# Matmuls of constants ahead of five waits of TensorE in a four-engine transformer kernel

## The chip, the cores and the metric

The kernel runs on 1 core of one Trainium2 chip. The metric is the device time of one execution in microseconds. Three runs of the kernel before took 8233.64, 8234.31 and 8241.72 us; the median, 8234.31 us, is what the change is compared with. The engines are named as the profile names them: PE is TensorE, PEld its weight loads, DVE is VectorE, ACT is ScalarE, POOL is GpSimd, SP is SyncE.

## The reference, cut to what matters

64 images of 224x224 are cut into 196 patches each; with two class tokens there are 198 tokens of width 128. The work for one batch of images, in float32:

```python
h = patches @ conv_w + pos                      # tower, 4 layers:
for i in range(4):
    y = layernorm(h); q, k, v = split(y @ qkv_w[i] + qkv_b[i])      # 8 heads of 16
    h = h + softmax(q @ k.T * scale) @ v @ proj_w[i] + proj_b[i]
    h = h + gelu(layernorm(h) @ fc1_w[i] + fc1_b[i]) @ fc2_w[i] + fc2_b[i]
h = concat(cls_tok, layernorm(h))
h = h + decayed_softmax_attention(layernorm(h), Wq, Wk, Wv)           # retention
h = h + mixture(layernorm(h), 8 experts, hidden 512, top 2)           # moe 0
h = h + decayed_linear_attention(layernorm(h), 4 heads)               # linear
h = h + mixture(layernorm(h), 8 experts, hidden 256, top 2)           # moe 1
```

Every expert is computed for every token; the gates of the six experts that were not chosen are zero.

## The kernel before

The activations lie transposed, channels on the 128 partitions and tokens along the free dimension. A group is 2 images, 396 columns (`NC`). Two groups, A and B, go through the same program side by side, each with its own SBUF tiles (`hA`, `hB`, ...) and its own four PSUM banks (`psA`, `psB`). A hardware loop of 8 iterations (`ITERS`) holds two rounds of both groups: 16 rounds in all, 32 passes of a group, 64 images.

The order of the work is written out by a planner ahead of time. `stream()` lists the steps of one group with an estimated duration and the steps each follows; `merged()` interleaves the lists of the two groups into one order per engine, by those estimates. Each engine then runs its order strictly one after the other. A step waits for semaphores (`pe.wait_ge(...)`) and raises one when it is done, so a wait at the head of TensorE's queue also holds back all work of the other group that stands behind it. The change does not touch the planner, so the order of the steps stays as it is.

The steps of a layer that matter here, with their lines:

- `stat` (L735): a matmul with the matrix of 1/128 over the squares gives mean squares; ACT takes logarithm and exponential in PSUM (L980, L982), DVE scales into `z` (L1117).
- `qk` (L743): four products of `z` with `wqk`, 128x396 each. ACT reads the first two as `q` (L986) and the last two as eight heads of keys (L996); DVE rounds and splits `q` (L1125, L1127) and makes the low parts of the keys (L1136). `v` (L752) reuses bank 0 once the first `q` has been read.
- `smax` (L767): for each of 8 heads the scores, of which only the row maxima are wanted; DVE takes them from PSUM (L1144), 8 times. `max_rows` (L776) turns the maxima, and DVE makes with them the shifted `q` (L1160, the semaphore `q_aug`).
- `st` (L791, L793): the scores again, transposed, 16 steps of four matmuls in float32r into banks 0 and 1 by turns; ACT exponentiates each (L1013) into a ring of six tiles. A step waits for the exponential two steps earlier. `av` (L805), `headsum` (L814) and `proj` (L820) follow.
- `fc1` (L827), gelu on ACT (L1030, with a load of its table before and of the logarithm's table after), `fc2` (L832).
- In a mixture: `gate` (L907) gives 8 logits per token; DVE finds the top two and makes the weights in a chain of some twenty small instructions (`top`, `gates`, to L1236); `gateT` (L928) turns them, ACT reads them (L1071), and `spread` (L922) repeats an expert's row over all partitions. `up` (L915) and `down` (L938) are the experts' products.

A matmul of float32 operands is two instructions in the trace, one of float32r or bfloat16 is one. `identb` is the identity and `expertb` the eight selection matrices of the experts, ones and zeros; both are bfloat16, written before the loop and only read in it.

Of the kernel before, what the change touches and what calls it, by code (L numbers as in the profile page):

```python
# [27 lines left out]
NC = NB * TOK  # L28
# [361 lines left out]
def tower_kernel(nc, x, conv_w, pos_t, vecs, w_qk, w_v, w_v_pad, w_p, w_fc1, w_fc2, w_ret, w_lin, coef, gates, gate_b,  # L390
# [4 lines left out]
    with ExitStack() as ctx:  # L395
# [24 lines left out]
        identb = sb("identb", [D, D], BF16)  # L420
# [4 lines left out]
        expertb = sb("expertb", [D, E, D], BF16)  # L425
# [15 lines left out]
        for g in range(NG):  # L441
            G = Group()
# [263 lines left out]
        def bank(G, k):  # L706
            return G.ps[:, k, 0:NC]

        with nc.Fori(0, ITERS) as it:
            with nc.Block() as block:  # L710

                @block.tensor
                def _(pe):
                    for g, (engine, op, i, _, _, kind, n, rnd, counts) in ORDER:
# [24 lines left out]
                            pe.matmul(bank(G, 1), center[:, :], G.h[:, :], start=True, stop=True).then_inc(S["cen_psum"], 1)  # L739
                        elif op == "qk":  # L740
                            w = wqk[:, n, i, :] if kind == "qkv" else wret[:, i, :] if kind == "retention" else wlin[:, i, :]
                            pe.wait_ge(S["z"], at["z"])
                            pe.matmul(bank(G, i), w, G.z[:, :], start=True, stop=True).then_inc(S["qk_psum"], 1)  # L743
                        elif op == "v":
# [9 lines left out]
                            mm.then_inc(S["v_psum"], 1)  # L754
                        elif op == "smax" and kind == "qkv":

                            pe.wait_ge(S["k"], at["k"] + i + 1)
                            pe.wait_ge(S["q_parts"], at["q_parts"] + 1 + i // 4)
                            pe.wait_ge(S["v"], at["v"] + 1)
# [19 lines left out]
                        elif op == "st" and kind == "attn":  # L779
# [2 lines left out]

                            grp, rest = divmod(i, 4 * NB)
                            b, j = divmod(rest, 4)
                            pe.wait_ge(S["q_aug"], at["q_aug"])
                            if i >= 2:
                                pe.wait_ge(S["exp"], at["exp"] + i - 1)
# [35 lines left out]
                                mm.then_inc(S["proj_psum"], 1)  # L823
                        elif op == "fc1":
                            b, f = divmod(i, 2)
                            pe.wait_ge(S["z"], at["z"] - (NB - 1 - b))
                            pe.matmul(piece(G, 0, b, f), fc1[:, n, f * D:(f + 1) * D], G.z[:, image(b)],  # L827
                                      start=True, stop=True).then_inc(S["fc1_psum"], 1)
# [32 lines left out]
                        elif op in ("av", "probsum") and kind == "retention":  # L861
                            pe.wait_ge(S["exp"], at["exp"] + NB)
                            for b in range(NB):
                                for kt in range(2):
                                    w = G.vr[:, 2 * b + kt, :] if op == "av" else ones[0:TT, :]
                                    mm = pe.matmul(G.ps[:, 0 if op == "av" else 1, b * TOK:(b + 1) * TOK], w,
                                                   G.p[0:TT, b, kt * TOK:(kt + 1) * TOK], start=(kt == 0), stop=(kt == 1))
                            mm.then_inc(S["av_psum" if op == "av" else "sum_psum"], 1)
                        elif op == "norm":

                            pe.wait_ge(S["sq"], at["sq"] + i + 1)
                            if i == 1:
                                pe.wait_ge(S["floor"], at["floor"] + 1)
                            pe.matmul(bank(G, 3), ones[:, :], G.sq, start=True, stop=True).then_inc(S["stat_psum"], 1)
                        elif op == "st" and kind == "linear":
                            b, first = i // 2, 2 * (i % 2)
                            place = 2 if i == 1 else 0
                            pe.wait_ge(S["q"], at["q"] + 1)
                            pe.wait_ge(S["k"], at["k"] + 1)
                            if i == 1:  # L880
                                pe.wait_ge(S["v"], at["v"] + 1)
                            if i >= 2:
                                pe.wait_ge(S["decayed"], at["decayed"] + 2 * i - 3)
                            for kt in range(2):
                                for j in range(2):
                                    r = slice(32 * (first + j), 32 * (first + j) + 32)
                                    mm = pe.matmul(G.ps[0:TT, place + j, kt * TOK:(kt + 1) * TOK],
                                                   G.k[r, 0, b * TOK + kt * TT:b * TOK + (kt + 1) * TT],
                                                   G.q[r, 0, b * TOK:(b + 1) * TOK], start=True, stop=True)
                            mm.then_inc(S["st_psum"], 1)  # L890
                        elif op == "av" and kind == "linear":
                            pe.wait_ge(S["v"], at["v"] + 1)
                            pe.wait_ge(S["decayed"], at["decayed"] + 2 * (i + 1))
                            for kt in range(2):
                                for j in range(LH):
                                    mm = pe.matmul(G.ps[32 * j:32 * j + 32, 2, i * TOK:(i + 1) * TOK],
                                                   G.vr[:, 2 * i + kt, 32 * j:32 * j + 32],
                                                   G.p[0:TT, LH * i + j, kt * TOK:(kt + 1) * TOK],
                                                   start=(kt == 0), stop=(kt == 1))
                            mm.then_inc(S["av_psum"], 1)  # L900
                        elif op == "proj" and kind == "linear":
                            pe.wait_ge(S["o"], at["o"] + 1)
                            pe.matmul(bank(G, 3), wob[:, :], G.q[:, 1, :], start=True, stop=True).then_inc(S["proj_psum"], 1)
                        elif op == "gate":
                            pe.wait_ge(S["z"], at["z"])
                            for u in range(U):
                                mm = pe.matmul(G.ps[0:TT, 3, u * E:(u + 1) * E], src[:, u * TT:(u + 1) * TT], wg[:, n, :],  # L907
                                               start=True, stop=True)
                            mm.then_inc(S["gate_psum"], 1)
                        elif op == "up":  # L910

                            r = i + i // ft
                            if r >= 2:
                                pe.wait_ge(S["up_read"], at["up_read"] + r - 1)
                            pe.matmul(bank(G, r % 2), w1[n][:, i, :], src[:, :], start=True, stop=True)\  # L915
                                .then_inc(S["up_psum"], 1)
                        elif op == "spread":

                            r = i * (ft + 1) + ft
                            pe.wait_ge(S["gateT"], at["gateT"] + 1)  # L920
                            pe.wait_ge(S["up_read"], at["up_read"] + r - 1)
                            pe.matmul(bank(G, r % 2), expertb[:, i, :], G.ct[:, :], start=True, stop=True)\  # L922
                                .then_inc(S["up_psum"], 1)
                        elif op == "gateT":

                            pe.wait_ge(S["parts"], at["parts"] + 1)
                            for u in range(U):
                                mm = pe.matmul(G.ps[:, 3, u * TT:(u + 1) * TT], G.cc[:, u, :],  # L928
                                               identb[0:TT, 0:TT], start=True, stop=True)
                            mm.then_inc(S["gateT_psum"], 1)  # L930
                        elif op == "down":
                            e, f = divmod(i, ft)
                            pe.wait_ge(S["up_read"], at["up_read"] + i + e + 1)
                            if f == 0 and e == 1:
                                pe.wait_ge(S["gateT"], at["gateT"] + 1)
                            if f == 0 and e >= 2:
                                pe.wait_ge(S["term"], at["term"] + e - 1)
                            pe.matmul(bank(G, 2 + e % 2), w2[n][:, i, :], G.hid[:, i % 4, :], start=(f == 0),  # L938
                                      stop=(f == ft - 1)).then_inc(S["down"], 1)
                        elif op == "out_turn":  # L940
                            pe.wait_ge(S["h"], at["h"] + 1)
                            for u in range(U):
                                mm = pe.transpose(G.ps[0:TT, 0, u * D:(u + 1) * D], G.h[:, u * TT:(u + 1) * TT], ident[:, :])
                            mm.then_inc(S["out_psum"], 1)
                        else:
                            raise ValueError(op)
# [444 lines left out]
```

## Time and profile before

| | |
|---|---|
| median of the three runs | 8234.31 us |
| the profiled execution's own time | 8228.7 us |
| its span, first to last instruction | 8227.0 us |
| PE busy | 7087.5 us, 86% |
| ACT busy | 5332.9 us, 65% |
| DVE busy | 3991.0 us, 49% |
| mean granted TensorE clock | 0.938 of full speed |

Full speed of TensorE's clock is 2.4 GHz, and half of it, 1.2 GHz, is the other level that the records show. The span is the time between the first and the last instruction of the profiled execution. An iteration of the hardware loop takes 1010 us. A group of instructions is shown with its count, its busy time, the mean of one, and the time for which its engine was idle just before it.

### The profile page before, as it was taken

What the parts mean: (1) busy time and instruction counts of PE and PEld (TensorE: products, weight loads), DVE (VectorE), ACT (ScalarE), POOL (GpSimd) and SP (SyncE); (2) the same over time, 40 slices, a digit from 0 to 9 for tenths busy, and PEclk for the clock granted to TensorE, in tenths of its full rate; (3) what the DMA queues carried; (4) which work ended last, traced back from release to release, by engine and by line L of the source; (5) the groups of instructions that cost most, each with busy time, mean ns of one, the idle gap of its engine ahead of it and who ended that gap; (6) DMA issues with size and microseconds to landing.
All of it is one profiled execution on the core that took longest, in us unless ns stands there. A gap on an engine that the chain in (4) does not pass through costs nothing. (4 is left out here: it accounts for less than half of the span.)

```text
span 8227.0 us, 118712 instructions
## 1 busy us (share of the span) xinstructions
PE 7087.5 (86%) x42852; PEld 4972.1 (60%) x42852; DVE 3991.0 (49%) x8532; ACT 5332.9 (65%) x11248; POOL 279.9 (3%) x204
## 2 busy tenths in 40 slices
PE   4898888989889898898988989889898898978889
PEld 3656656566565665656556565665656656566565
DVE  3535446363453635536355463544535446354553
ACT  1766747667576675757757576575765757657576
POOL 1000000000000000000000000000000000000000
PEclk9999989999899998999989999899998999989999
DMA  3010020100202002020020201102010020200202
GB/s 82 1 20 7 1 26 1 23 3 1 26 1 24 2 1 26 1 25 1 1 26 1 25 1 11 15 1 25 1 21 6 1 25 1 24 2 1 25 1 25
DMA packets 115863, 105.66 MB, mean 13 GB/s; under 512 B 8020, under 2 KB 113760, under 8 KB 114624
## 3 DMA queue, kind: packets, MB, share of 16 engines
q1 hardware_dynamic: 102240, 91.19, 8.8%
q8 instruction: 375, 6.14, 0.3%
q10 hardware_dynamic: 13024, 6.49, 0.3%
q14 instruction: 224, 1.84, 0.1%
HBM read 91.17 MB, written 6.49 MB: 12 GB/s over the span
## 5 line engine op out<-in xcount | busy, mean ns | idle before, releaser
L791 PE MATMUL psB<-q_partsB,keysB 128*99 128x198 f32 x2048 | 529.5, 299 | 224.9 <-ACT workB L1013 192.4
L1013 ACT ACTIVATE workA<-psA 99x396 f32<-99x396 f32 x1024 | 483.6, 499 | 359.1 <-PE psA L793 354.7
L791 PE MATMUL psA<-q_partsA,keysA 128*99 128x198 f32 x2048 | 535.1, 302 | 199.4 <-ACT workA L1013 176.2
L1066 ACT ACTIVATE workB<-psB,vec 128x396 f32<-128x396 f32 x768 | 452.0, 591 | 379.1 <-PE psB L915 372.7
L938 PE MATMUL psA<-workA,w 128*128 128x396 f32 x1536 | 645.2, 506 | 0.0
L938 PE MATMUL psB<-workB,w 128*128 128x396 f32 x1536 | 635.0, 499 | 0.0
L1066 ACT ACTIVATE workA<-psA,vec 128x396 f32<-128x396 f32 x768 | 440.2, 590 | 296.2 <-PE psA L915 293.9
L1013 ACT ACTIVATE workB<-psB 99x396 f32<-99x396 f32 x1024 | 483.3, 501 | 136.7 <-PE psB L793 132.0
L791 PEld LDWEIGHTS psA<-q_partsA,keysA 128*99 128x99 f32 x2048 | 388.1, 190 | 280.8 <-issue 239.7
L791 PEld LDWEIGHTS psB<-q_partsB,keysB 128*99 128x99 f32 x2048 | 351.1, 171 | 314.4 <-issue 253.9
L1144 DVE TENSOR_REDUCE negmB<-psB 99x4 f32<-99x788 f32 x512 | 485.9, 974 | 81.3 <-PE psB L767 77.8
L1144 DVE TENSOR_REDUCE negmA<-psA 99x4 f32<-99x788 f32 x512 | 479.2, 973 | 80.4 <-PE psA L767 78.2
L793 PE MATMUL psA<-q_partsA,keysA 128*99 128x198 f32 x2048 | 490.9, 281 | 0.0
L915 PE MATMUL psB<-workB,w 128*128 128x396 f32 x1024 | 427.7, 502 | 34.4 <-ACT workB L1066 34.4
L793 PE MATMUL psB<-q_partsB,keysB 128*99 128x198 f32 x2048 | 455.6, 263 | 0.0
L915 PE MATMUL psA<-workA,w 128*128 128x396 f32 x1024 | 449.5, 525 | 1.0
L1243 DVE SCALAR_TENSOR_TENSOR workA<-psA,vec,qA 128x396 f32<-128x396 f32 x224 | 140.9, 629 | 613.6 <-PE psA L938 613.6
L938 PEld LDWEIGHTS psA<-workA,w 128*128 128x128 f32 x1536 | 295.8, 195 | 214.1 <-issue 33.8
L938 PEld LDWEIGHTS psB<-workB,w 128*128 128x128 f32 x1536 | 293.7, 192 | 213.3 <-issue 9.4
L767 PE MATMUL psA<-keysA,q_partsA 128*99 128x198 f32 x2048 | 331.1, 296 | 77.7 <-ACT vaA L1001 49.6
L793 PEld LDWEIGHTS psA<-q_partsA,keysA 128*99 128x99 f32 x2048 | 393.1, 192 | 0.7
L1243 DVE SCALAR_TENSOR_TENSOR workB<-psB,vec,qB 128x396 f32<-128x396 f32 x224 | 141.0, 629 | 485.8 <-PE psB L938 484.7
(374 smaller groups left out, 15636.6 us busy)
## 6 DMA issues: line engine op xcount, KB each, us to landing
arenaA<-in_x SPq DMA_DIRECT2D x204, 189.0 KB, 10.0
arenaB<-in_x SPq DMA_DIRECT2D x204, 189.0 KB, 9.6
w<-in_m_w SPq DMA_DIRECT2D x2, 2048.0 KB
out<-workA ACTq DMA_DIRECT2D x16, 198.0 KB
out<-workB ACTq DMA_DIRECT2D x16, 198.0 KB
w<-in_m_w SPq DMA_DIRECT2D x2, 1024.0 KB
wqk<-in_w_qk SPq DMA_DIRECT2D x1, 1024.0 KB
fc<-in_w_fc SPq DMA_DIRECT2D x2, 512.0 KB
```

The lines of the kernel that those rows point to most:

```text
L767: mm = pe.matmul(G.ps[0:TT, (i * NB + b) % 4, qt * TOK:(qt + 1) * TOK], G.q_parts[:, i // 4, b * TOK + qt * TT:b * TOK + (qt + 1) * TT], G ...
L791: pe.matmul(o, G.k_high[:, 4 * grp + j, keys_of], G.q_parts[:, grp, b * TOK:(b + 1) * TOK], start=True, stop=False)
L793: mm = pe.matmul(o, G.k_low[:, 4 * grp + j, keys_of], G.q_parts[:, 2 + grp, b * TOK:(b + 1) * TOK], start=False, stop=True)
L915: pe.matmul(bank(G, r % 2), w1[n][:, i, :], src[:, :], start=True, stop=True)\
L938: pe.matmul(bank(G, 2 + e % 2), w2[n][:, i, :], G.hid[:, i % 4, :], start=(f == 0), stop=(f == ft - 1)).then_inc(S["down"], 1)
L1013: act.activation(G.ring[0:TT, i % RING, :], G.ps[0:TT, i % 2, 0:2 * TOK], ACT.Exp, scale=HD ** -0.5).then_inc(S["exp"], 1)
L1066: act.activation(G.hid[:, i % 4, :], bank(G, r % 2), ACT.Gelu_apprx_tanh if n == 0 else ACT.Relu, bias=v("m0_b1" if n == 0 else "m1_b1", i ...
L1144: dve.tensor_reduce(G.negm[:, i], src, X, ALU.max, negate=True).then_inc(S["max"], 1)
L1243: dve.scalar_tensor_tensor(out=G.acc if i == 0 else G.sq, in0=bank(G, 2 + i % 2), scalar=v("m0_b2" if n == 0 else "m1_b2", i), in1=G.cb[:, ...
```

## The change

A helper `keep_warm(pe, G, k, times)` issues `times` matmuls with `identb` as weights and the first 396 columns of `expertb` as the moving operand, into bank `k` of the group. They wait for nothing, raise no semaphore, and nobody reads what they write. It is called ahead of the waits of five steps, once per step and group: 3 matmuls into bank 3 before `qk`, 6 into bank 1 before the first `smax` (behind a wait that the two `q` have been read from banks 0 and 1), 5 into bank 2 before the first `st`, 3 into bank 3 before the first `fc1`, and 6 into bank 2 before `gateT`. In a layer that is 17 for a group, in a mixture 6.

```diff
+        busy = expertb[:, :, :].rearrange("p e d -> p (e d)")[:, 0:NC]
+
+        def keep_warm(pe, G, k, times):
+
+            for _ in range(times):
+                pe.matmul(bank(G, k), identb[:, :], busy, start=True, stop=True)
...
                             w = wqk[:, n, i, :] if kind == "qkv" else wret[:, i, :] if kind == "retention" else wlin[:, i, :]
+                            if kind == "qkv" and i == 0:
+                                keep_warm(pe, G, 3, 3)
                             pe.wait_ge(S["z"], at["z"])
...
                         elif op == "smax" and kind == "qkv":
 
+                            if i == 0:
+                                pe.wait_ge(S["q"], at["q"] + 2)
+                                keep_warm(pe, G, 1, 6)
                             pe.wait_ge(S["k"], at["k"] + i + 1)
...
                             b, j = divmod(rest, 4)
+                            if i == 0:
+                                keep_warm(pe, G, 2, 5)
                             pe.wait_ge(S["q_aug"], at["q_aug"])
...
                             b, f = divmod(i, 2)
+                            if i == 0:
+                                keep_warm(pe, G, 3, 3)
                             pe.wait_ge(S["z"], at["z"] - (NB - 1 - b))
...
                         elif op == "gateT":
 
+                            keep_warm(pe, G, 2, 6)
                             pe.wait_ge(S["parts"], at["parts"] + 1)
```

## Rows read from the trace of the kernel before

**Rows 1.** The page: span, busy times, and the granted clock in 40 slices

```profile
span 8227.0 us, 118712 instructions
...
PE 7087.5 (86%) x42852; PEld 4972.1 (60%) x42852; DVE 3991.0 (49%) x8532; ACT 5332.9 (65%) x11248; POOL 279.9 (3%) x204
...
PEclk9999989999899998999989999899998999989999
```

**Rows 2.** Groups by line: count | busy us, mean ns | idle before, who ended it

```profile
L791 PE MATMUL psB<-q_partsB,keysB 128*99 128x198 f32 x2048 | 529.5, 299 | 224.9 <-ACT workB L1013 192.4 <-DVE q_partsB L1160 32.5
...
L767 PE MATMUL psA<-keysA,q_partsA 128*99 128x198 f32 x2048 | 331.1, 296 | 77.7 <-ACT vaA L1001 49.6 <-DVE negmA L1144 21.0 <-DVE q_partsA L1127 5.0
...
L743 PE MATMUL psA<-zA,wqk 128*128 128x396 f32 x512 | 185.1, 505 | 0.0
...
L827 PE MATMUL psA<-zA,fc 128*128 128x198 f32 x512 | 109.0, 336 | 0.0
...
L928 PE MATMUL psA<-identb,ccA 99*128 99x99 bf16 x128 | 13.5, 241 | 32.8 <-DVE ccA L1236 32.8
...
L928 PE MATMUL psB<-identb,ccB 99*128 99x99 bf16 x128 | 11.1, 209 | 12.8 <-DVE ccB L1236 12.8
```

**Rows 3.** Chain of waits through a layer of the last iteration: start, us, what

```profile
7400.34 2.17 PE psB L743 x6
...
7402.54 0.58 ACT keysB L996
...
7408.66 0.46 PE psA L791
...
7433.52 2.01 PE psA L743 x6
```

**Rows 4.** PE's timeline in a mixture, and the weight loads of L922

```profile
2645.01 0.33 PE L922 MATMUL psB<-ctB,expertb 128*128 128x396 bf16 x1
2645.18 0.83 PE L915 MATMUL psB<-zB,w 128*128 128x396 f32 x2
...
L922 PEld LDWEIGHTS psA<-ctA,expertb 128*128 128x128 bf16 x256 | 26.0, 102 | 68.0 <-issue 31.4 <-ACT ctA L1071 11.8
```

**Rows 5.** Stretches: length, busy of PE, PEld, DVE, ACT, POOL, clock, DMA, GB/s

```profile
1308.80:1312.20 3.40, 1.03 (x10) 0.89 (x10) 3.24 (x6) 3.27 (x8) 0.00 (x0) 1.00 0.00 0
1312.20:1315.60 3.40, 3.40 (x18) 3.02 (x16) 2.46 (x4) 1.84 (x6) 0.00 (x0) 0.50 0.00 0
1339.50:1342.90 3.40, 1.69 (x22) 0.95 (x18) 3.24 (x6) 3.25 (x7) 0.00 (x0) 1.00 0.00 0
2254.30:2257.70 3.40, 1.11 (x20) 0.60 (x12) 3.24 (x6) 3.27 (x7) 0.00 (x0) 1.00 0.00 0
2616.10:2619.50 3.40, 0.99 (x9) 0.60 (x8) 2.58 (x12) 0.66 (x2) 0.00 (x0) 1.00 1.16 122
2619.50:2622.90 3.40, 3.40 (x7) 1.78 (x6) 0.00 (x0) 0.94 (x2) 0.00 (x0) 0.50 1.16 122
```

**Rows 6.** Stretches: the same layer in two iterations, twice

```profile
656.71:721.36 64.65, 56.66 (x403) 44.74 (x402) 39.68 (x69) 38.56 (x87) 12.70 (x11) 0.89 0.01 4
1670.78:1733.84 63.06, 55.20 (x404) 43.73 (x402) 39.87 (x69) 38.55 (x87) 12.90 (x11) 0.92 0.02 4
785.81:851.47 65.66, 55.55 (x450) 44.11 (x449) 40.27 (x72) 48.82 (x115) 0.00 (x0) 0.92 0.01 1
1797.96:1862.80 64.84, 54.59 (x449) 43.27 (x449) 40.16 (x72) 48.78 (x115) 0.00 (x0) 0.95 0.00 1
```

**Rows 7.** PE's timeline in a layer: start, us, line, [idle before, releaser]

```profile
1308.59 0.58 PE L767 MATMUL psA<-keysA,q_partsA 128*99 128x198 f32 x4 [0.93 <-ACT vaA L1001]
1311.54 0.31 PE L791 MATMUL psB<-q_partsB,keysB 128*99 128x198 f32 x1 [2.37 <-ACT workB L1013]
...
1323.50 0.60 PE L735 MATMUL psB<-workB,meanm 128*128 128x198 f32 x2
1324.17 0.33 PE L791 MATMUL psA<-q_partsA,keysA 128*99 128x198 f32 x1
...
1343.31 0.46 PE L791 MATMUL psA<-q_partsA,keysA 128*99 128x198 f32 x1 [2.01 <-ACT workA L1013]
```

## The prediction, made before the result was known

> **What bounds the kernel now.** I read the page first. PE is busy for 86% of the span, ACT for 65%, DVE for 49%, and the granted clock reads 8 or 9 tenths in the slices, never 10 [rows 1]. So PE is the busiest engine, it loses something to its clock, and 14% of the span is idle time that a matmul could use without harm. The mean clock of 0.938 means that 8227 x (1 - 0.938) x 2 = 1020 us, a good eighth of the span, ran at 1.2 GHz. Next the groups by line, for the idle time ahead of each of the five places [rows 2]. Then the chain of waits, to see which steps set the end. In a layer it hands over several times: `qk` on PE, the reading of the keys on ACT, an exponential, a stretch of `st` and `smax` on PE, the maxima and the shifted `q`, exponentials and gelu on ACT, then PE again until the next `qk` [rows 3]. Neither engine bounds the layer alone; what matters is whether an added matmul stands on a PE piece of that chain. Last the stretches and the timeline, for what PE did before its clock fell.
>
> **How the clock behaves here.** From 1308.8 to 1312.2 PE was busy for 1.03 us out of 3.4, at clock 1.00; the 3.4 us after that ran at 0.50 [rows 5]. The same follows on the stretches from 1339.5 (1.69 us busy by modelled ends), 2254.3 (1.11 us) and 2616.1 (0.99 us) [rows 5]. So the clock fell behind stretches in which PE was mostly idle, and work placed in them may keep it up.
>
> What does that save? The same layer, in an iteration with more of it and in one with less, took 64.65 us at clock 0.89 and 63.06 at 0.92, that is 14.2 and 10.1 us at half speed, so 1.59 us for 4.1; and 65.66 at 0.92 against 64.84 at 0.95, 0.82 us for 4.0 [rows 6]. The clocks are rounded, so this is 0.2 to 0.4 us per us, or 0.7 to 1.3 us for a slow stretch as rows 5 cut them (3.4 us); I take 1.0. The most it can be is half of its PE work, 3.4 / 2 = 1.7 us. In the second mixture PE was busy throughout the slow stretch and DVE not at all [rows 5]; there I take 1.3.
>
> **What one added matmul costs.** The nearest operation is `spread`: bfloat16, 128x396. It is written down with 0.33 us, but the next matmul starts 0.17 us after it [rows 4]; the rest is the pipeline's drain. So a filler takes 0.165 us of PE's issue at full clock and twice that at half clock, and an idle time in brackets is some 0.17 us longer for issue than it reads. There are 4 x 17 + 2 x 6 = 80 fillers for a group in a pass, 32 passes, 2560 in all: 422 us of PE time at full clock. What matters is how much of this finds idle time.
>
> The weight load of `spread` takes 0.102 us and, judging by the 0.17 us to the next start, is hidden behind matmuls [rows 4]. The Trainium skill (TensorE: Matmul & The Clock Gate, section "Part 3: Packing small matmuls — row/col tiling") says that weight loads overlap running matmuls only if they go to other rows of the array; these use all rows. By that rule a filler would cost 0.27 us, and the 46 fillers per round that I find on the path below would add 16 x 46 x 0.1 = 74 us, for some 8330 us. The row above speaks against it.
>
> **The five places, per round of both groups (16 rounds).**
>
> `qk`, 3 fillers, 0.495 us. For group A the idle time before the line is 0.0 in all its 512 instructions [rows 2], and the chain goes through both groups' `qk`, from PE into ACT's reading of the keys [rows 3]. Nothing hides it. Group B's first layer waits for its `z` in one round of two and is covered there; elsewhere I allow for gaps of some hundredths: 7.5 of the 8 sites at 0.46 us, 3.5 us. The bound above is 8 x 0.495 = 4.0 us, the one below 0, if a later wait swallowed it all; the chain speaks against that.
>
> First `smax`, 6 fillers, 0.99 us. In group A's later layers the idle time is 0.93 us, 1.1 us for issue [rows 7]: covered. Where the place is tight (group A in the second layer, group B from the second on) PE next runs into an idle 2.0 to 2.4 us, waiting for an exponential that ACT makes only after the keys [rows 7]; the overrun of 0.7 to 0.9 us comes out of that, and DVE is busy for 3.24 of the 3.4 us in such stretches with the low keys [rows 5], so the maxima do not start later. 0.1 us. If that cover were gone it would be about 3 us.
>
> First `st`, 5 fillers, 0.825 us. The idle time before it that ended with the shifted `q` is 32.5 us for group B [rows 2], over the 48 waits of its later three layers, 0.68 each and 0.85 for issue: just covered. In group A's third and fourth layers the wait is not there: the `stat` before ends at 1324.10, for issue 0.17 us earlier, and `st` follows at 1324.17 [rows 7], which leaves 0.24 us and an overrun of 0.6. It delays the second `stat` behind it, for which ACT waits; I put 0.4 us on the path for each. Group A's second layer runs partly at half clock, 0.6 to 1.9 us, taken as 1.0; group B's first layer, with no gap, 0.5. Together 0.8 + 1.0 + 0.5 = 2.3 us; bounds 1 and 4.
>
> First `fc1`, 3 fillers, 0.495 us, 8 sites. Idle before it 0.0 [rows 2], but gelu stands behind its table's load on ACT, and PE's work of that time waits there anyway. 0; if that cover fails, 8 x 0.48 = 3.9 us.
>
> `gateT`, 6 fillers. Group A's idle time is 32.8 us and group B's 12.8 us [rows 2], each half of its 32 passes' worth: group A in the second mixture (1.8 us each) and group B in the first (0.8) are covered. The other two stand in a stretch where PE is never idle: 0.99 us for B; for A, which begins at half clock, 1.3 us. 2.3 us.
>
> Costs: 3.5 + 0.1 + 2.3 + 0 + 2.3 = 8.2 us per round, 131 us in all.
>
> **What the clock gives back.** The fillers of `smax` land in the stretch from 1339.5 (group B, three layers a round) and from 2254.3 (group A's second layer), those of `gateT` in that from 2616.1. Each takes about 1 us out of the idle time there. With the clock kept up: 3 x 1.0 + 1.0 + 1.3 = 5.3 us. In group A's third and fourth layers the filler ends before the `smax` of 1308.59, and the 2.37 us of idle behind it stay [rows 7]; I count 4 in 10 of these two, 0.8 us. In the first layer, where the clock falls both before `smax` and before `st`, 0.75 us. Together 6.85 us, 110 us in all. New slow stretches elsewhere are as likely as others that go by chance, so 0.
>
> Sum: 131 - 110 = 21 us slower than the profiled execution's 8228.7 us. The median stands 5.6 us above that execution, so 8234.3 + 21 = 8255 us.
>
> **Rivals.**
>
> The clock pays more. If a slow stretch costs its full half of PE work, 1.4 us, and the falls at 1312.2 go too, eight in a round are gone: 8 x 1.4 = 11.2 against 8.2 us, 16 x 3.0 = 48 us faster, 8186 us. It decides at 8.2 / 6.6 = 1.2 us for a stretch with the number of stretches as I count it (3 + 1 + 1 + 0.8 + 0.75), still inside what [rows 6] give. For it: in the slow stretch after 1312.2 PE was busy for all of 3.4 us while ACT and DVE had room [rows 5]. Against it: both pairs of [rows 6] say less on average, and DVE's eight maxima follow soon behind. The Trainium skill (TensorE: Matmul & The Clock Gate, section "Part 1: The HAM clock gate") holds that throttled is the default and activity releases it; by that rule the fillers help, and the stretches of rows 5 go the same way.
>
> The delays add up. If the overruns before `fc1` and `st` are on the path in full, 3.9 + 1.7 us per round more: 90 us, 8345 us. For it: neither has idle time before it. Against it: ACT's table loads around gelu.
>
> The change does not do what it says. If matmuls of constants do not hold the clock, or only move the idle stretch, the costs stay alone: 8234 + 131 = 8365 us. Nothing in this trace shows either: no filler has run in it.
>
> **How the numbers follow.** My forecast has 0.38, the clock's rival 0.36, the delays 0.14, the change without effect 0.12. The forecast's own range is 8225 to 8290 us. 0.2% is 16 us, about what a measurement of this kernel can tell from no change. Of the forecast's 0.38, 0.03 lies below that band, 0.16 within and 0.19 above; of the rival's 0.36, 0.35 is faster and 0.01 within; the other two are slower, less 0.01. So faster 0.38, same 0.18, slower 0.44. The range leaves out most of the last case above and some of the clock's rival below: 8165 to 8345 us.
>
> **What would show it.** In the profile of the changed kernel, the mean clock should rise from 0.938 to about 0.96 (6.6 of some 19 slow stretches a round, 1020 us / 16 / 3.4). The fillers should show 0.17 us apart. The stretch after the first `smax` of group B should stand at clock 1.00 in the later layers, and the one after group A's second `gateT` too, while the one after group A's third `smax` should still fall often. `qk` and the tight `gateT` should start later by the fillers' length. The layers should last within 1 us of 64.8. If the mean clock stays below 0.945, the gain was wrong; if it rises as said and the layers still grow by over 2 us, the costs before `fc1` or `st` were; if the layers shrink, a slow stretch cost more than 1.0 us.

## The result, and the profile after

The changed kernel took 8250.79 us (median of 20 runs) against 8231.64 us for the kernel before (20 runs): ratio 1.0025, 95% interval 1.0018 to 1.0032. It is slower by some 20 us, near the 21 us of the forecast, but two of the sum's terms were off and cancelled, as the experiments show.

From the page of the changed kernel, the busy time of each engine:

```profile
PE 7369.4 (89%) x45412; PEld 5111.5 (62%) x45412; DVE 3985.0 (48%) x8532; ACT 5337.2 (65%) x11248; POOL 279.8 (3%) x204
```

And from its view by core, the span and the mean granted clock:

```profile
core 0: 8249.4 us, clock 0.958
```

Against [rows 1] PE has 2560 matmuls more and is busy for 282 us more, DVE and ACT are as before, and the clock rose from 0.938 to 0.958: the time at half speed went from 8227 x 0.062 x 2 = 1020 us to 8249.4 x 0.042 x 2 = 693 us. So the change did what it says: some 327 us of half speed are gone, and yet the kernel is slower.

Groups by line in the changed kernel (count | busy us, mean ns | idle before it, who ended it). L805 was L791, L779 was L767, L945 was L928; L714 is the helper:

```profile
L805 PE MATMUL psB<-q_partsB,keysB 128*99 128x198 f32 x2048 | 525.7, 298 | 151.3 <-ACT workB L1030 151.3
...
L779 PE MATMUL psA<-keysA,q_partsA 128*99 128x198 f32 x2048 | 324.6, 292 | 35.9 <-DVE negmA L1161 21.6 <-ACT vaA L1018 11.9
...
L714 PE MATMUL psA<-expertb,identb 128*128 128x396 bf16 x1280 | 284.1, 352 | 0.0
...
L945 PE MATMUL psB<-identb,ccB 99*128 99x99 bf16 x128 | 10.9, 207 | 0.0
```

The fillers took idle time at three places: ahead of `st` 225 became 151 us and the wait for the shifted `q` is gone, ahead of `smax` 78 became 36, ahead of `gateT` of group B 12.8 became 0 [rows 2]. Ahead of `gateT` of group A 32.8 became 16.8. Ahead of `qk` of group A there was none to take, and there is none now.

Where did the time go? Each round was cut at group A's second `qk` product of each layer, at its convolution and at its two `gate` steps, and the pieces averaged over the eight iterations and both rounds (us; half speed: time at half clock):

| piece | change of its length | change of its time at half speed |
|---|---|---|
| convolution, to layer one | +0.76 | +0.8 |
| layer one | -0.67 | -7.4 |
| layer two | -0.03 | -6.4 |
| layer three | -0.17 | -3.8 |
| layer four, retention, to the first gate | -0.73 | -4.2 |
| first mixture, to the second gate | +2.79 | +3.7 |
| second mixture, to the next convolution | -0.58 | -3.4 |
| sum, times 16 rounds | +1.37, 22 us | |

The layers got shorter by 1.6 us a round together, and one piece took it all back: the first mixture, the only one besides the convolution whose clock was lower than before.

Stretches of the changed kernel (length, busy of PE, PEld, DVE, ACT, POOL, clock, DMA, GB/s). First group B's first `smax` in a third layer and what followed, then group A's idle time and what followed, then the second `gateT` of group A, then an idle time in the first mixture and what followed:

```profile
3860.60:3864.00 3.40, 2.18 (x22) 1.95 (x20) 3.22 (x5) 2.95 (x8) 0.00 (x0) 1.00 0.00 0
3864.00:3867.40 3.40, 3.24 (x39) 2.57 (x38) 3.37 (x5) 1.78 (x6) 0.00 (x0) 1.00 0.00 0
...
3826.50:3829.90 3.40, 1.04 (x8) 0.63 (x7) 3.24 (x6) 3.25 (x7) 0.00 (x0) 1.00 0.00 0
3829.90:3833.30 3.40, 3.40 (x19) 3.36 (x20) 2.50 (x4) 1.89 (x6) 0.00 (x0) 0.50 0.00 0
...
4126.80:4130.20 3.40, 2.28 (x18) 1.19 (x18) 3.04 (x15) 1.01 (x3) 0.00 (x0) 1.00 1.16 128
4130.20:4133.60 3.40, 3.23 (x14) 1.75 (x18) 0.32 (x2) 1.82 (x5) 0.00 (x0) 1.00 1.18 128
...
4082.40:4085.80 3.40, 1.25 (x5) 0.59 (x4) 0.86 (x2) 3.34 (x6) 0.00 (x0) 1.00 0.00 0
4085.90:4089.30 3.40, 3.40 (x6) 1.67 (x5) 0.18 (x1) 1.18 (x2) 0.00 (x0) 0.50 0.00 0
```

The stretches from 3860.6 and 4126.8 are those of [rows 5] from 1339.5 and 2616.1: PE busy for 2.2 instead of 1.7 and for 2.3 instead of 1.0 us, and the clock stays. [rows 5] have what followed on the second of them in the kernel before; on the first there followed

```profile
1342.90:1346.30 3.40, 2.99 (x18) 3.02 (x19) 2.30 (x4) 2.33 (x7) 0.00 (x0) 0.50 0.00 0
```

The stretch from 3826.5 is that from 1308.8, unchanged: the filler ends ahead of it, and the clock falls. The last pair is new: the kernel before has that idle time as well, and the clock fell behind it in 2 of its 16 first mixtures, against 13 of 16 in the changed kernel.

### The profile page after: what moved, and what is told of

Its sections match the earlier page's. It is cut to its first block and busy times, and to the rows that moved or that the text cites. A ratio compares the mean times of both kernels' runs of the same rounds, so it can differ in the third digit from the quotient of the medians.

```text
span 8249.4 us, 123832 instructions
## 1 busy us (share of the span) xinstructions
PE 7369.4 (89%) x45412; PEld 5111.5 (62%) x45412; DVE 3985.0 (48%) x8532; ACT 5337.2 (65%) x11248; POOL 279.8 (3%) x204
## 5 line engine op out<-in xcount | busy, mean ns | idle before, releaser
L805 PE MATMUL psB<-q_partsB,keysB 128*99 128x198 f32 x2048 | 525.7, 298 | 151.3 <-ACT workB L1030 151.3
L955 PE MATMUL psB<-workB,w 128*128 128x396 f32 x1536 | 648.3, 508 | 0.0
L955 PE MATMUL psA<-workA,w 128*128 128x396 f32 x1536 | 632.3, 497 | 0.0
L805 PE MATMUL psA<-q_partsA,keysA 128*99 128x198 f32 x2048 | 490.2, 284 | 130.0 <-ACT workA L1030 128.6
L805 PEld LDWEIGHTS psB<-q_partsB,keysB 128*99 128x99 f32 x2048 | 346.1, 169 | 235.6 <-issue 215.2
L805 PEld LDWEIGHTS psA<-q_partsA,keysA 128*99 128x99 f32 x2048 | 346.2, 169 | 208.9 <-issue 191.9
L931 PE MATMUL psB<-workB,w 128*128 128x396 f32 x1024 | 436.1, 511 | 34.4 <-ACT workB L1083 34.4
L931 PE MATMUL psA<-workA,w 128*128 128x396 f32 x1024 | 443.0, 518 | 1.0
L807 PE MATMUL psA<-q_partsA,keysA 128*99 128x198 f32 x2048 | 441.3, 260 | 0.0
L779 PE MATMUL psA<-keysA,q_partsA 128*99 128x198 f32 x2048 | 324.6, 292 | 35.9 <-DVE negmA L1161 21.6
L807 PEld LDWEIGHTS psB<-q_partsB,keysB 128*99 128x99 f32 x2048 | 349.0, 170 | 3.2
```

What stands on the lines that cost most here:

```text
L779: mm = pe.matmul(G.ps[0:TT, (i * NB + b) % 4, qt * TOK:(qt + 1) * TOK], G.q_parts[:, i // 4, b * TOK + qt * TT:b * TOK + (qt + 1) * TT], G ...
L805: pe.matmul(o, G.k_high[:, 4 * grp + j, keys_of], G.q_parts[:, grp, b * TOK:(b + 1) * TOK], start=True, stop=False)
L807: mm = pe.matmul(o, G.k_low[:, 4 * grp + j, keys_of], G.q_parts[:, 2 + grp, b * TOK:(b + 1) * TOK], start=False, stop=True)
```

## The experiments

Each kernel was timed against the kernel before on the same chip, and the ratios are those of that comparison. There were three comparisons besides that of the result, each with kernels of its own, and the kernel before itself took 8245.00, 8222.81 and 8244.78 us in them, up to 0.27% apart. So a ratio is good to its interval, but kernels of different comparisons are known against each other to some 0.3% only. The traces are set against the one trace of the kernel before.

### One place at a time

Each is the kernel before with the helper and one of its calls:

```diff
+                            if kind == "qkv" and i == 0:
+                                keep_warm(pe, G, 3, 3)
...
+                            if i == 0:
+                                keep_warm(pe, G, 2, 5)
```

(and so on; here those ahead of `qk` and `st`.)

> Only the 3 matmuls of constants ahead of qk, none at the other four places. Theory 1 (place by place, as in the prediction): the place has no idle time, so 16 x 3.5 = 56 us slower than before, ratio 1.007, with the mean clock as before within 0.003 (0.938). Rival (the later waits swallow it): within 10 us of before, and the idle time before st at L791 shorter by as much. The timed layers two to four should be longer by 0.9 us each under theory 1, by 0 under the rival.

Ratio 1.0024 (1.0015 to 1.0033), clock 0.941. Some 20 us, well under 56, but over nothing. The trace tells part of why. The third layer of a first round, the kernel with `qk`'s fillers:

```profile
1309.96:1375.77 65.81, 55.58 (x455) 43.63 (x454) 40.16 (x72) 48.77 (x114) 0.00 (x0) 0.95 0.01 1
```

Against 64.84 us at the same clock of 0.95 [rows 6] that is 0.97 us more, the 0.9 to 1.0 us that the two groups' fillers should cost. The size was right. In other iterations the same layer took 64.3 us, with half as much time at half speed, or 66.3, with half as much again. Over the whole trace the half speed is 8268.5 x 0.059 x 2 = 976 us, 44 us less than before, worth some 15 us by the price of a third layer below (1.13 us for 3.4 us; an estimate), and the span is 8268.5 - 8227.0 = 41.5 us longer, which is 56 less these 15. Why the ratio gives only half of these 41.5 us no run shows.

> Only the 6 matmuls of constants ahead of the first smax, with the wait for the two q. Theory 1: nearly all of the clock's gain in the layers comes from here and costs 0.1 us a round: 3 stretches of group B, 1 of group A's second layer, some of the rest, 5.3 us per round by 1.0 us each, 85 us faster, ratio 0.990, mean clock 0.955 or above. If a slow stretch costs 1.5 us, 125 us faster. Rival (the fillers delay smax and the maxima): layers two to four not shorter than 64.1 to 64.8 us although the clock is up, ratio 0.998 to 1.005.

Ratio 0.9900 (0.9885 to 0.9916), clock 0.951: 82 us faster, as forecast for this place (58.8 us between the two spans). Three pieces of its trace, a third layer in one iteration and in another, and a first mixture:

```profile
3792.62:3855.02 62.40, 53.87 (x462) 41.90 (x460) 39.96 (x72) 48.59 (x114) 0.00 (x0) 1.00 0.01 1
286.05:349.58 63.53, 55.08 (x461) 43.23 (x460) 40.20 (x72) 48.59 (x114) 0.00 (x0) 0.97 0.01 1
3457.56:3599.01 141.45, 130.67 (x508) 74.63 (x506) 44.75 (x124) 92.73 (x155) 0.00 (x0) 0.95 0.03 4
```

The layer is the same but for one slow stretch, which costs 63.53 - 62.40 = 1.13 us; from 64.84 us with two [rows 6] it is 1.2 us each. Here the clock did not fall behind group A's first `smax` either, in 11 of the 16 third layers; in the fourth layer it still fell there in 15 of 16. And the first mixture, in which this kernel has no filler at all, takes 141.45 us where the kernel before took 138.57, in 13 of 16 rounds: its loss in the changed kernel is not the doing of the fillers inside it alone.

> Only the 6 matmuls of constants ahead of gateT. Theory 1: 2.3 us per round for the two tight places (group A in the first mixture, group B in the second) against 1.3 us for the slow stretch behind group A's second gateT: 16 us slower, ratio 1.002; from the second mixture's gate to the next round's start about 0.3 to 0.7 us shorter, and the first mixture's stretch longer by 1.3. Theory 2, from the changed kernel's trace: the first mixture also lost 3 to 4 us a round because its clock fell once more, at the idle 2.2 us that ACT's table loads leave there; if that comes from gateT's own delay, it shows here too, and this kernel is 40 us or more slower.

Ratio 1.0035 (1.0022 to 1.0049), clock 0.934, below that of before: 29 us slower, between the two readings. 13 of its 16 first mixtures took 142.7 to 143.0 us, as the slow ones of the changed kernel do, and the piece behind the second gate was 0.7 us shorter in the first round, 0.4 in the second, as forecast.

> Only the 5 matmuls of constants ahead of the first st. Theory 1: 2.3 us per round of cost, a gain only in the first layer (0.3 us): 32 us slower, ratio 1.004, layers three and four longer by 0.4 us, mean clock within 0.004 of 0.938. Rival (the whole overrun of 0.6 us in group A's layers is on the path, and group B's covered ones are not covered): layers three and four longer by 0.6 to 1.2 us, 60 us slower.

Ratio 1.0017 (1.0008 to 1.0026), clock 0.940: 14 us, half of what I had. Layers three and four were longer by 0.2 to 0.3 us instead of 0.4, and the second layer by 1.3 us, with 1.1 us more at half speed; 1.0 had been put there.

> Only the 3 matmuls of constants ahead of the first fc1. Theory 1 (the prediction): hidden behind ACT's loads of the gelu and logarithm tables, 0, ratio 1.000, layers within 0.1 us of 64.85 where the clock is as before. Theory 2 (what the other four leave over): alone they came to +20, -82, +29 and +14 us, together -19, and the whole change to +20, so this place would be worth +39 us, 0.3 us for each of 128 sites, ratio 1.005. A third reading: 0 here, and the 39 us come from places acting on each other, through where the slow stretches fall.

Ratio 1.0010 (1.0001 to 1.0019), clock 0.936: 8 us. The layers with the clock as before took 64.8 to 65.1 us. The reading by which it costs next to nothing holds best. The five places alone come to +0.24 - 1.00 + 0.35 + 0.17 + 0.10 = -0.14%, together they make +0.25%. That looks like 32 us from the company they are in. But it rests on ratios from three comparisons, each of the five known to some 0.1%, and the spans of the traces say the opposite: +41.5 - 58.8 + 47.0 + 19.6 + 8.5 = +58 us alone, +22 together. So the places do not simply add up, but how much they cost or spare each other, and even the sign, is not shown by the totals.

### Is it the streaming that counts?

The fillers ahead of `smax` with 4 columns instead of 396:

```diff
+                                for _ in range(6):
+                                    pe.matmul(G.ps[:, 1, 0:4], identb[:, :], busy[:, 0:4], start=True, stop=True)
```

> As the kernel with smax's place alone, but each of the 6 matmuls of constants has 4 columns instead of 396: the same wait, the same number of instructions, hardly any streaming. Theory 1 (the idle time has to be filled with streaming): no gain, ratio 0.999 to 1.002, mean clock 0.938 as before, layers three at 64.8 us. Rival (the waits' order or the instructions as such, not their work, shift the steps): ratio 0.990 as with 396 columns.

Ratio 0.9997 (0.9988 to 1.0006), clock 0.938: nothing at all. The rival falls. What counts is PE's work in the idle time, not the instructions or their order.

### What the places do to each other

In the changed kernel the clock falls behind group A's first `smax` in the third and fourth layer, every time; with `smax`'s fillers alone it did not in 11 of 16 third layers. That is where the traces show the places at work on each other. The 2.36 us of idle time there were filled with four repeats of that `smax`, in the changed kernel:

```diff
+                            again = 5 if i == 0 and g == 0 and n >= 2 else 1
-                            for b in range(NB):
+                            for b in list(range(NB)) * again:
```

> The whole change, and the first smax of group A in layers three and four does its matmuls five times instead of once, into the 2.36 us of idle time behind it. Theory 1 (the places act on each other through this idle time: with smax alone the clock stayed up there, with the whole change it fell, 1.25 us each): layer three from 64.7 to 65.0 us in the changed kernel to 63.5 to 63.8, with no time at half speed, 2.2 to 2.5 us a round, 35 to 40 us faster than the changed kernel, ratio to before 0.998. Rival (in company the costs of qk, st and fc1 add up to more than alone, whatever the clock): no faster than the changed kernel, 1.0025.

Ratio 0.9967 (0.9955 to 0.9980), clock 0.963: 27 us faster than before. Against the changed kernel it is 48 us by the ratios, 34 us by the medians and 30 us by the two spans; forecast were 35 to 40. Its third layer:

```profile
3818.50:3882.12 63.62, 58.49 (x499) 45.76 (x498) 39.96 (x72) 48.87 (x114) 0.00 (x0) 1.00 0.01 1
```

Two things stand in this line. The clock is at 1.00, and a slow stretch less makes the layer 1.0 us shorter than the 64.65 us of the changed kernel. And at full clock, with nothing of `qk`, `st` and `fc1`, the layer takes 62.40 us; so these three cost 63.62 - 62.40 = 1.22 us a layer. I had 0.9 for `qk`, 0.4 for `st`, 0 for `fc1`.

### The first mixture

The idle 2.15 us ahead of group B's 29th `up` product, filled in the changed kernel:

```diff
+                            if n == 0 and g == 1 and i == 28:
+                                pe.wait_ge(S["term"], at["term"] + 6)
+                                keep_warm(pe, G, 3, 8)
```

> The whole change, and in addition 8 matmuls of constants in the idle 2.15 us ahead of group B's 29th up product in the first mixture, behind a wait for the sixth term. Theory 1 (the 3 to 4 us that the first mixture lost in the changed kernel come from a clock that falls behind this idle time, because the change moved it against the clock's own stretches): this stretch goes from 139.2 and 142.75 us to 139.2 in both rounds or less, about 2 to 3 us a round, 30 to 50 us faster than the changed kernel, 10 to 30 us faster than before, ratio 0.998. Rival (the loss is the delay of the tight gateT places themselves): no faster than the changed kernel, ratio 1.002 to 1.004.

Ratio 1.0029 (1.0018 to 1.0041), clock 0.956: no faster than the changed kernel. My theory seemed to fall, and its rival to stand. From PE's timeline:

```profile
4606.09 1.50 PE L714 MATMUL psB<-expertb,identb 128*128 128x396 bf16 x8
4608.41 0.93 PE L934 MATMUL psB<-workB,w 128*128 128x396 f32 x2 [0.81 <-ACT workB L1086]
...
4620.65 0.83 PE L742 MATMUL psB<-workB,meanm 128*128 128x396 f32 x2
...
4624.96 0.93 PE L746 MATMUL psB<-hB,center 128*128 128x396 f32 x2 [2.49 <-DVE hB L1274]
...
4627.54 1.69 PE L742 MATMUL psB<-workB,meanm 128*128 128x396 f32 x2
```

The first two rows show the idle time filled but for 0.81 us, and the matmuls behind it at full speed. The third is `stat` at full clock, two matmuls in 0.83 us. The fourth is group B's centering after 2.49 us of idle time, and in the last, 2.6 us later, the same two matmuls of `stat` take 1.69 us, which is half speed. So the clock fell behind the next idle time. That fall is not new, though: it is in the traces of the changed kernel and of the kernel before too, longer in the changed one. The stretch behind that idle time, in the changed kernel and in the kernel before:

```profile
3604.70:3608.10 3.40, 3.40 (x11) 1.51 (x11) 1.14 (x3) 1.00 (x3) 0.00 (x0) 0.50 0.00 0
...
3605.90:3609.30 3.40, 3.28 (x19) 1.65 (x18) 2.12 (x5) 1.05 (x2) 0.00 (x0) 0.51 0.00 0
```

Counted over the 16 first mixtures of each trace, behind the idle 2.49 us the clock fell in 14 of the kernel before, for 3.4 us; in 14 of the changed kernel, for 6.8 us in all but one; and in all 16 of this kernel, for 6.8 us. The filler did take away the slow stretch behind the idle 2.15 us, and with it 1.5 us: mixtures that took 142.75 us take 141.25. But 14 of the 16 now begin at half clock, where 10 did, and such a mixture takes 141.2 us where one that begins at full clock takes 139.2 to 139.3. What brings the clock down ahead of the mixture was not tested. Next both idle times of the mixture's end were filled, and the repeats of `smax` from above kept:

```diff
+                            if g == 1 and n == 2:
+                                pe.wait_ge(S["up_read"], at["up_read"])
+                                keep_warm(pe, G, 1, 9)
```

> The same, and matmuls of constants also in the two idle times of the first mixture's end, 8 ahead of group B's 29th up product and 9 ahead of its third centering. Theory 1 (filling only the first of the two let the clock fall at the second): the first mixture's stretch at 138.5 to 139 us in both rounds, against 139.2 and 142.75 in the changed kernel; with the layers' gain 4.5 to 5 us a round, 75 us faster than the changed kernel, ratio to before 0.993. Rival (the tight gateT places delay the mixture by more than their 2.3 us): the stretch stays above 140.5 us with the clock up.

Ratio 0.9919 (0.9906 to 0.9933), clock 0.967: 67 us faster than before. Against the changed kernel it is 87 us by the ratios, 74 by the medians and 61 by the spans, the repeats included; forecast were 75. The first mixture averaged 138.7 us in one round and 138.3 in the other, and 137.3 where no slow stretch fell into it; with the repeats alone it averaged 141.4. The rival falls: `gateT`'s fillers are all still there.

### A version that beats both

Fillers only where the profile shows idle time, none ahead of `fc1` or of most `qk`, `st` and `gateT`:

```diff
+                            if kind == "qkv" and i == 0 and g == 1 and n == 0 and rnd == 0:
+                                keep_warm(pe, G, 3, 12)
...
+                            if n == 0 and g == 0 and rnd == 0:
+                                pe.wait_ge(S["max"], at["max"] + HEADS - 1)
+                                keep_warm(pe, G, 0, 6)
...
+                            if i == 0 and g == 0 and n == 0:
+                                keep_warm(pe, G, 2, 5)
...
+                            if g == 0 and n == 1:
+                                keep_warm(pe, G, 2, 6)
```

with `smax`'s six, the repeats and the two places of the first mixture as above.

> A version aimed at idle time alone: no matmuls ahead of fc1, none where qk, st and gateT have no idle time. Kept: 6 ahead of the first smax, 5 ahead of group A's first st in the first layer, 6 ahead of group A's gateT in the second mixture. Added: the first smax of group A in layers three and four repeats its matmuls four times more (1.3 us into the 2.37 us behind it), 6 ahead of group A's max_rows in the first layer of a first round, 12 ahead of group B's first qk there, 8 ahead of group B's 29th up product in the first mixture, 9 ahead of group B's third centering. Theory 1 (a slow stretch costs 1.2 to 1.5 us of a layer and up to 1.7 in a mixture, and each goes when its idle time is half filled): smax's 82, gateT's 11, 38 for the first mixture, some 20 for the rest, 150 us faster, ratio 0.982, mean clock above 0.975, layers three and four at 62.4 us in every round. Rival (more work on PE delays the path as the clock gains): not faster than the kernel with smax alone, ratio 0.990.

Ratio 0.9787 (0.9774 to 0.9801), 8047.96 us, 175 us faster than before; forecast were 150. Its span is 8046.0 us, its clock 0.975. A third layer and a first mixture of it, as stretches:

```profile
3738.11:3800.49 62.38, 55.36 (x477) 43.42 (x476) 40.00 (x72) 48.66 (x114) 0.00 (x0) 1.00 0.00 1
3892.58:4029.90 137.32, 127.52 (x523) 73.45 (x523) 44.77 (x124) 92.82 (x155) 0.00 (x0) 1.00 0.03 4
```

It has 1360 fillers besides the repeats, half of the change's, and 8046 x 0.025 x 2 = 400 us at half speed instead of 693. The mixture takes 137.32 us at full clock, the same as the 137.3 us of the kernel with both idle times filled, which has `gateT`'s fillers in it besides: at full clock they cost nothing there, as group A's then stand in an idle time of 1.94 us. In the second mixture group B's do cost: its first rounds take 51.8 us here and 52.8 in every kernel with them, 1.0 us for six fillers.

A kernel between, with `smax`'s fillers and the covered `gateT` only:

> The 6 matmuls ahead of the first smax and, of those ahead of gateT, only group A's in the second mixture, which stand in an idle time of 1.8 us. Theory 1: both places are covered and keep the clock up, so smax's 82 us and 16 x 0.7 = 11 us more, 93 us faster, ratio 0.989. If the delay of the tight gateT places was what cost, nothing of it is left here. Rival (it is all chance of where slow stretches fall): anything between 40 and 110 us faster, with the first mixture's stretch at 138.5 or 141.5 us regardless.

Ratio 0.9925 (0.9911 to 0.9938), clock 0.953: 62 us faster where 93 were forecast. Against `smax` alone it is no clear gain: the medians are equal (8163.85 and 8164.23 us), the spans 5.5 us apart, though the piece behind the second gate was 1.8 us a round shorter than before. The third layer took 63.5 us in nearly every iteration, with the slow stretch behind group A's first `smax` back again, though nothing had been added to the layers. That is near the rival's reading: whether the clock falls behind an idle time that is left unfilled hangs on things elsewhere in the kernel.

## Why the prediction came out right, and where it did not

Point by point, by its own steps.

*The filler's price*, 0.165 us at full clock. Right: eight in a row took 1.50 us by modelled ends, 1.33 us of issue, above. The Trainium skill's rule on weight loads (TensorE: Matmul & The Clock Gate, "Part 3: Packing small matmuls — row/col tiling") is not borne out by these either: a weight load of 0.1 us and a matmul fit into 0.166 us.

*`qk`, 3.5 us a round.* Right in size for a layer (0.97 us at equal clock), not for the kernel with this place alone, where 20 us of the 56 were measured; the clock's falls shifted and gave some 15 us back, and the rest is open.

*First `smax`, 0.1 us, and four slow stretches saved.* Right in the total: by the sum 16 x (3 x 1.0 + 1.0 + 0.8 + 0.75 - 0.1) = 87 us alone, measured 82 (58.8 between the spans). Its parts were not: the layers got 5.6 us a round shorter, near the sum's 5.45, but the first mixture 2.4 us longer. And of the falls behind group A's first `smax`, of which 4 in 10 were to go, none of 32 went in the changed kernel, while the first layer lost 7.4 us of half speed, over two slow stretches, where the sum had 0.75 of one.

*First `st`, 2.3 us.* Too high: 14 us alone, where 16 x 2.3 = 37 were forecast; the 0.8 us for layers three and four was 0.4, the 1.0 for the second layer held. *First `fc1`, 0.* 8 us at most, so the cover held nearly. Together with `qk` they cost 1.22 us in a third layer at full clock, against 1.3.

*`gateT`, 2.3 us against 1.3 saved.* In the second mixture (its first rounds) 53.5 us became 52.8 in the changed kernel and 51.8 without group B's tight fillers: these cost 1.0 us as forecast, and the slow stretch that went was worth 1.7 us, not 1.3. In the first mixture group A's cost 1.0 us where it begins at half clock: the idle 1.08 us ahead of `spread` comes 41.4 us after the gate instead of 40.4. Where it begins at full clock, as in 6 of 16 rounds of the changed kernel, they cost nothing. The prediction took PE as never idle there.

*The price of a slow stretch, 1.0 us.* This term was too low: 1.13 to 1.2 us in a third layer. In a second layer of the changed kernel it was more still; it took these times in two iterations:

```profile
3264.13:3326.71 62.58, 55.63 (x475) 43.61 (x474) 39.67 (x72) 47.50 (x111) 0.00 (x0) 1.00 0.01 1
4274.14:4339.77 65.63, 58.71 (x475) 45.54 (x474) 39.76 (x72) 47.62 (x111) 0.00 (x0) 0.95 0.01 1
```

3.05 us for two slow stretches, 1.5 us each. And more of them went: 21.8 us of half speed a round left the four layers, 6.4 stretches of 3.4 us where the sum had 5.55. At 1.15 us each, the third layer's price taken for all four (an estimate), that is 7.4 us instead of 5.6; the layers' cost then comes to 7.4 - 1.6 = 5.8 us, and I had 5.9. With the 0.76 us that the convolution lost, layers and convolution stand 1.2 us a round below the sum.

*New slow stretches elsewhere, 0.* This step failed. I took the clock's falls as tied to their idle times, one by one. But behind one and the same idle time the clock falls in one round and not in another, and for 3.4 us or for 6.8, and the change moved that too. In the first mixture the kernel before spent 9.3 us at half clock in most rounds; the changed kernel 3.4 to 6.8 us in its better rounds and 16.3 in ten of sixteen:

```profile
3485.60:3624.77 139.17, 129.01 (x518) 73.84 (x518) 44.77 (x124) 92.76 (x155) 0.00 (x0) 0.98 0.03 5
3980.94:4123.66 142.72, 133.37 (x519) 76.17 (x518) 44.77 (x124) 93.07 (x155) 0.00 (x0) 0.94 0.03 4
```

The slower kind comes from three things. Group A's `gateT` fillers delay it by 1.0 us; the clock falls behind the idle 2.15 us, where it mostly did not before; and behind the idle 2.49 us it stays down for 6.8 instead of 3.4 us. The first mixture lost 2.8 us a round where 1.3 were forecast: 24 us in all beyond the sum. The 1.2 us of the layers and convolution, 19 us in all, and 0.3 us in the second mixture cancel it. That the sum stood to 2 us is luck: it had the sizes of single fillers mostly right, and the clock's share wrong in both directions. The Trainium skill's rule that activity releases the throttle (the same page, "Part 1: The HAM clock gate") agrees with `smax`'s place, where fillers of 396 columns raised the mean clock to 0.951 and fillers of 4 columns left it at 0.938. Where the fillers stand counts as well: `gateT`'s and `fc1`'s alone gave PE more work too, and the mean clock was 0.934 and 0.936, no higher than before.

*The rival on the clock* had the price nearly right (1.4 us, against 1.1 to 1.7 by place), and failed on the falls behind group A's first `smax`, which stayed. *The delays add up* is refuted by the layer at full clock, *the change does not do what it says* by the clock of 0.958.

Open: what decides, for an idle time of 2.1 to 2.5 us, whether the clock falls behind it and for how long. It differs from one iteration of the same code to the next, and no run here controls it.

## What to carry to other kernels

Put matmuls that nobody needs only into idle time that the trace shows, as many as fit before the wait ends, and look for that idle time ahead of every wait, not only ahead of the steps that seem slow: at a place without idle time each can cost its full 0.17 us, as ahead of `qk` and of the second mixture's `gateT`. Fill all of the long idle times (here those of 2.1 to 2.5 us too): with some of them left, the clock's falls came more often or lasted longer behind those, in parts of the kernel that were not touched, and took part of the gain. And judge a single place by a stretch at equal clock, since in the total the clock's falls elsewhere can hide or feign some 0.2%.

## What the runs showed of the hardware that was not expected

The same layer of the same program takes 62.6, 64.2 or 65.6 us in different iterations of one execution, according to whether none, one or two slow stretches fall into it. Such a slow stretch of 3.4 us cost 1.1 to 1.2 us in a third layer, 1.5 us in a second layer and 1.7 us in the second mixture. Matmuls of 4 columns in the idle time did nothing for the clock (0.938), matmuls of 396 raised it to 0.951. And behind the same idle 2.15 us the clock fell in 2 of 16 rounds of the kernel before and in 13 of 16 of the changed one, behind the idle 2.49 us in 14 of 16 of both, for 3.4 us in the one and mostly 6.8 us in the other.
